# The first batch of a fused decoder layer on one core: load order, preparation and the place of the cross attention keys

### What does this kernel compute?

```python
def exterior(p1, p2):
    parts = [p1[..., i] * p2[..., j] - p1[..., j] * p2[..., i] for i, j in _PAIRS]
    L = jnp.stack(parts, axis=-1)
    n = jnp.maximum(jnp.linalg.norm(L, axis=-1, keepdims=True), 1e-12)
    return L / n
...
write_lines, read_lines = exterior(w1, w2), exterior(r1, r2)   # w1..r2: projections of x, [B, T, H, 4]
Jw = jnp.einsum('bthi,ij->bhtj', write_lines, _J6)
outer = Jw[..., :, None] * Jw[..., None, :]
M_causal = jnp.cumsum(outer, axis=2)
rd_M = jnp.einsum('bhti,bhtij->bhtj', rd, M_causal)             # rd: read_lines, heads first
bias = jnp.abs(jnp.einsum('bhti,bhsi->bhts', rd_M, Jw)) * bias_scale.reshape(1, H, 1, 1)
logits = jnp.where(mask, -jnp.inf, std_logits + bias)
attn = jax.nn.softmax(logits, axis=-1)
...
x = _layernorm(x + _L0_attn_ref(x, ...))
x = _layernorm(x + _L0_xattn_ref(x, ctx_768, ...))
x = _layernorm(x + _L0_ffn_ref(x, ...))
```

### What was edited?

x of batch 0 and columns 768 to 1023 of `wall` (those of the lines) are loaded first, and TensorE's first wait is for these. The value projection runs next to the line projection, the two projections of queries and keys come later, the last one behind the first moment. VectorE's preparation is cut in two: signs and weights behind the line chain, the rest at the end of "lead"; the 16 masks are written by ScalarE. In "lead" the norm's power becomes a square root on ScalarE and a reciprocal on VectorE. The bank counters start by a semaphore increment instead of small instructions. Batch 0's cross attention keys are made in steps 2 and 4 of the "first" self attention, with the wait for their weights and the scaling of `wq_s`.

```diff
     if lead:
-        return ([("gl", 0), ("proj", 0), ("proj", 1), ("take_gl", 0), ("lines", 0), ("lines", 1), ("lines", 2), ("norms", 0),
-                 ("take_proj", 0), ("take_proj", 1), ("vproj", 0)] + [("keys", c) for c in range(2)] +
-                [("take_v", 0), ("outer", 0), ("outer", 1), ("stage", 0), ("moment", 0), ("take_moment", 0),
-                 ("moment", 1), ("take_moment", 1)])
+        return [("gl", 0), ("vproj", 0), ("take_gl", 0), ("lines", 0), ("lines", 1), ("lines", 2), ("norms", 0), ("prep", 0),
+                ("take_v", 0), ("proj", 0), ("outer", 0), ("outer", 1), ("stage", 0), ("take_proj", 0), ("moment", 0),
+                ("take_moment", 0), ("proj", 1), ("take_proj", 1), ("moment", 1), ("take_moment", 1), ("prep", 1)]
     steps = []
...
         steps += [k for k in own.get(n, []) if cross_part or k[0] != "keys"]
+        if not cross_part:
+            steps += {2: [("keys", 0)], 4: [("keys", 1)]}.get(n, [])
         if next_part:
...
         prepared, prepared2, pooled = sem("prepared"), sem("prepared2"), sem("pooled")
-        setup = sem("setup")
+        setup, lines_in, masks_ready = sem("setup"), sem("lines_in"), sem("masks_ready")
         xt_loaded, xr_loaded, ctx_loaded = sem("xt_loaded"), sem("xr_loaded"), sem("ctx_loaded")
...
+            sp.dma_start(xp[:, :, 1:T + 1], xT[0, :, :].rearrange("(k p) t -> p k t", p=P)).then_inc(xt_loaded, 16)
+            sp.dma_start(wall_s[:, :, 768:1024], wall[:, 768:1024].rearrange("(k p) n -> p k n", p=P)).then_inc(lines_in, 16)
             sp.dma_start(cst[:, :], const).then_inc(loaded, 16)
             sp.dma_start(bias_s[:, :], bias).then_inc(loaded, 16)
-            sp.dma_start(wall_s[:, :, :], wall.rearrange("(k p) n -> p k n", p=P)).then_inc(loaded, 16)
-            sp.dma_start(xp[:, :, 1:T + 1], xT[0, :, :].rearrange("(k p) t -> p k t", p=P)).then_inc(xt_loaded, 16)
+            sp.dma_start(wall_s[:, :, 0:768], wall[:, 0:768].rearrange("(k p) n -> p k n", p=P)).then_inc(loaded, 16)
...
         def _(pe):
-            pe.wait_ge(loaded, 16 * 3)
-            pe.wait_ge(prepared, 5)
+            pe.wait_ge(lines_in, 16)
+            pe.wait_ge(setup, 1)
...
                 def proj(j):
+                    if u.s is None and j == 0:
+                        pe.wait_ge(prepared, 4)
                     o = d_free("g1", j)
...
                     mm.then_inc(d_ready, 1)
+                    if u.s is None and j == TT - 1:
+                        pe.drain().then_inc(xt_used, 1)
...
                 def vals_proj():
+                    if u.s is None:
+                        pe.wait_ge(loaded, 16 * 3)
                     o = d_free("vproj")
...
                     mm.then_inc(d_ready, 1)
-                    pe.drain().then_inc(xt_used, 1)
+                    if u.s is not None:
+                        pe.drain().then_inc(xt_used, 1)
...
+                    if u.x is None and p == 0:
+                        pe.wait_ge(prepared, 5)
+                        pe.wait_ge(masks_ready, 1)
                     act_took("t", 0, p // 2)
...
                     if n == 0:
-                        pe.wait_ge(ctx_loaded, 32 if u.s is None else 32 * u.s + 32)
+                        pe.wait_ge(ctx_loaded, 32 * u.s + 32)
                     o = a_free("k", 2 * n), a_free("k", 2 * n + 1)
...
                     elif name == "keys":
-                        if n == 0 and u.s is None:
+                        if n == 0 and u.x is None:
                             pe.wait_ge(loaded2, 16 * 12)
...
         def _(act):
-            act.wait_ge(loaded, 16 * 3)
-            for r in range(RA):
-                nc.scalar.copy(turn_a[:, r:r + 1], ident[:, 0:1]).then_inc(a_done, 1)
+            act.sem_inc(a_done, RA)
...
                 for name, n in u.steps:
-                    if name == "turn_heads":
+                    if name == "norms" and u.s is None:
+                        act.wait_ge(lines_asked, 1)
+                        nc.scalar.activation(rn[:, :], ss[:, :], ACT.Sqrt).then_inc(lines_done, 1)
+                    elif name == "prep" and n == 0:
+                        act.wait_ge(loaded, 16 * 3)
+                        act.wait_ge(setup, 3)
+                        for h in range(H):
+                            ins = nc.scalar.activation(mask_s[:, h, :], mask, ACT.Identity, scale=sgn[:, h:h + 1])
+                        ins.then_inc(masks_ready, 1)
+                    elif name == "turn_heads":
                         nc.scalar.copy(turned_to(u, 0, n), ready("t", 0, n)[:, :]).then_inc(a_done, 1)
...
                 for name, n in u.steps:
-                    if name == "norms":
+                    if name == "norms" and u.s is not None:
                         pool.wait_ge(lines_asked, u.n + 1)
...
             nc.vector.memset(ones[:, :], 1.0).then_inc(setup, 1)
-            dve.wait_ge(loaded, 16 * 3)
-            dve.wait_ge(setup, 1)
-            nc.vector.tensor_scalar(sgn[:, :], bscale, 0.0, 2.0, ALU.is_ge, ALU.mult).then_inc(setup, 1)
-            dve.wait_ge(setup, 2)
-            nc.vector.tensor_scalar(sgn[:, :], sgn[:, :], -1.0, None, ALU.add).then_inc(setup, 1)
-            dve.wait_ge(setup, 3)
-            sg3 = sgn[:, :].unsqueeze(2).to_broadcast([P, H, DH])
-            for w in (bqkv[:, 0:D], wall_s[:, 0, 0:D], wall_s[:, 1, 0:D]):
-                w3 = w.rearrange("p (h d) -> p h d", d=DH)
-                nc.vector.scalar_tensor_tensor(out=w3, in0=w3, scalar=float(DH) ** -0.5, in1=sg3,
-                                               op0=ALU.mult, op1=ALU.mult).then_inc(prepared, 1)
-            for r in range(RD):
-                nc.vector.memset(scratch[:, 3 + r:4 + r], 0.0).then_inc(d_done, 1)
-            for r in range(RO):
-                nc.vector.memset(scratch[:, 6 + r:7 + r], 0.0).then_inc(o_done, 1)
-            for h in range(H):
-                nc.vector.tensor_scalar(mask_s[:, h, :], mask, sgn[:, h:h + 1], None, ALU.mult)
-            nc.vector.tensor_scalar(nsgn[:, :], sgn[:, :], -1.0, None, ALU.mult)
-            tt(absb[:, :], bscale, sgn[:, :], ALU.mult)
-            nc.vector.tensor_copy(ident_b[:, :], ident)
-            tt(before_b[:, :], tri, ident, ALU.subtract)
-            nc.vector.tensor_copy(spare[:, :], spare0).then_inc(prepared, 1)
-            dve.wait_ge(prepared, 5)
+            dve.sem_inc(d_done, RD)
+            dve.sem_inc(o_done, RO)
+
+            def prepare():
+                dve.wait_ge(loaded, 16 * 3)
+                dve.wait_ge(setup, 1)
+                nc.vector.tensor_scalar(sgn[:, :], bscale, 0.0, 2.0, ALU.is_ge, ALU.mult).then_inc(setup, 1)
+                dve.wait_ge(setup, 2)
+                nc.vector.tensor_scalar(sgn[:, :], sgn[:, :], -1.0, None, ALU.add).then_inc(setup, 1)
+                dve.wait_ge(setup, 3)
+                sg3 = sgn[:, :].unsqueeze(2).to_broadcast([P, H, DH])
+                for w in (bqkv[:, 0:D], wall_s[:, 0, 0:D], wall_s[:, 1, 0:D]):
+                    w3 = w.rearrange("p (h d) -> p h d", d=DH)
+                    nc.vector.scalar_tensor_tensor(out=w3, in0=w3, scalar=float(DH) ** -0.5, in1=sg3,
+                                                   op0=ALU.mult, op1=ALU.mult).then_inc(prepared, 1)
+                tt(absb[:, :], bscale, sgn[:, :], ALU.mult)
+
+            def prepare_rest():
+                nc.vector.tensor_scalar(nsgn[:, :], sgn[:, :], -1.0, None, ALU.mult)
+                nc.vector.tensor_copy(ident_b[:, :], ident)
+                tt(before_b[:, :], tri, ident, ALU.subtract)
+                nc.vector.tensor_copy(spare[:, :], spare0).then_inc(prepared, 1)
+                dve.wait_ge(prepared, 5)
...
                     dve.wait_ge(lines_done, u.n + 1)
+                    if u.s is None:
+                        nc.vector.reciprocal(rn[:, :], rn[:, :]).then_inc(setup, 1)
+                        dve.wait_ge(setup, 4)
                     tt(rd[:, :, :], ll[:, 1, :, :],
...
                 for name, n in u.steps:
-                    if name == "take_proj":
+                    if name == "prep":
+                        (prepare_rest if n else prepare)()
+                    elif name == "take_proj":
                         proj(n)
...
                         queries()
-                    elif name == "keys" and n == 0 and u.s is None:
+                    elif name == "keys" and n == 0 and u.x is None:
                         dve.wait_ge(loaded2, 16 * 12)
...
```

### Where does the old version spend its time?

How to read it: one execution, slowest core, us unless ns; L and a number is a source line. 1 busy time by engine, 2 the same in 40 slices (tenths; PEclk the granted TensorE clock), 3 DMA queues, 4 the chain that set the end, 5 groups by cost and what they waited for, 6 DMA issues and landing times.

```text
span 1051.4 us, 18507 instructions
## 1 busy us (share of the span) xinstructions
PE 899.7 (86%) x6447; PEld 641.0 (61%) x6447; DVE 659.7 (63%) x2131; ACT 446.2 (42%) x1477; POOL 309.3 (29%) x298
## 2 busy tenths in 40 slices
PE   4798998999889999989998999899989977999700
PEld 2556675667566666756675667566766666888600
DVE  4565876587658666776676667666754844233267
ACT  0272655256435643563456445535662510233200
POOL 1440022333032404140504060406004105477701
PEclk9979999999999999999999999999999989999855
DMA  9970000100020002000200010001001034789373
GB/s 262 381 283 21 16 2 1 59 19 2 1 76 2 2 2 76 2 1 2 76 2 1 21 56 2 1 11 56 1 2 41 1 126 117 227 284 299 108 288 115
DMA packets 51384, 79.93 MB, mean 76 GB/s; under 512 B 7696, under 2 KB 40016, under 8 KB 51296
## 3 DMA queue, kind: packets, MB, share of 16 engines
q1 hardware_dynamic: 40800, 53.55, 16.0%
q0 software_dynamic: 8192, 16.82, 4.5%
q10 hardware_dynamic: 2304, 8.39, 2.2%
HBM read 43.05 MB, written 35.72 MB: 75 GB/s over the span
## 4 chain that ended last, share of the span: by engine, by line
PE 53%; POOL 16%; DVE 15%; issue 7%; ACT 5%; DMA 3%; DVEq 0%; ACTq 0%; POOLq 0%; SPq 0%
POOL rn L1065 7%; PE bank L699 7%; POOL by_token L1118 6%; PE bank L685 5%; PE bank L743 5%; PE bank L714 4%; PE bank L585 4%; PE bank L652 4%; PE bank L754 3%; PE bank L569 3%; PE bank L618 2%; DVE abnl L1296 2%; ACT prpt L958 2%; PE bank L539 2%; DVE nm L1351 2%
## 5 line engine op out<-in xcount | busy, mean ns | idle before, releaser
L1065 POOL TENSOR_TENSOR rn<-ss,powers 128x64 f32<-128x64 f32 x8 | 84.6, 10576 | 248.6 <-DVE ss L1256 248.6
L958 ACT ACTIVATE prpt<-bank,nm 128x256 f32<-128x256 f32 x256 | 117.7, 472 | 89.6 <-DVE nm L1351 89.6
L949 ACT ACTIVATE prpt<-abnl,nm 128x128 f32<-128x128 f32 (+1 forms) x256 | 113.3, 444 | 35.8 <-DVE nm L1296 35.8
L1351 DVE TENSOR_REDUCE nm<-bank 128x2 f32<-128x512 f32 x128 | 82.3, 684 | 62.1 <-PE bank L699 61.4
L1296 DVE CUSTOM_DVE_ANT_0 abnl<-abnl,bank,nsgn 128x128 f32<-128x128 f32 (+1 forms) x256 | 91.5, 410 | 0.3
L969 ACT ACTIVATE abnl<-bank 128x384 f32<-128x384 f32 x128 | 55.6, 486 | 72.3 <-PE bank L589 71.2
L699 PE MATMUL bank<-kt,abnl 64*128 64x256 f32 x512 | 72.6, 401 | 12.9 <-ACT prpt L958 8.1
L1507 DVE COPY prpt<-bank 128x512 f32<-128x512 f32 x128 | 81.7, 679 | 0.0
L603 PE MATMUL bank<-cst,prpt 128*128 128x128 f32 x384 | 58.4, 284 | 17.7 <-DVE stage L1136 14.4
L714 PE MATMUL bank<-cst,prpt 128*128 128x128 f32 x512 | 71.7, 280 | 0.9
L699 PEld LDWEIGHTS bank<-kt,abnl 64*128 64x128 f32 x512 | 45.2, 186 | 42.6 <-ACT prpt L958 31.4
(11 more groups left out here) (204 smaller groups left out, 1787.2 us busy)
## 6 DMA issues: line engine op xcount, KB each, us to landing
slots<-zero SPq DMA_DIRECT2D x16, 512.0 KB, 5.9
by_token<-zero SPq DMA_DIRECT2D x16, 512.0 KB, 5.6
prpt<-wgu SPq DMA_DIRECT2D x32, 256.0 KB, 3.2
stage<-wdn SPq DMA_DIRECT2D x32, 128.0 KB, 3.5
abnl<-slots SPq DMA_DIRECT2D x16, 256.0 KB, 3.8
wall_s<-slots SPq DMA_DIRECT2D x16, 256.0 KB, 4.6
prpt<-by_token ACTq DMA_DIRECT2D x8, 512.0 KB, 5.2
ct<-ctxT SPq DMA_DIRECT2D x16, 192.0 KB
```

The lines of the kernel that those rows point to most:

```text
L949: ins = nc.scalar.activation(pr[:, h % RING, cols], nl[:, h % RING, cols], ACT.Exp, bias=nm[:, h % RING, j:j + 1], scale=-1.0, accum_out=r ...
L958: ins = nc.scalar.activation(pr[:, h % RING, j * T:(j + 1) * T], o[:, j * T:(j + 1) * T], ACT.Exp, bias=nm2[:, h % RING, j:j + 1], scale=1 ...
L1065: pool.tensor_tensor(rn[:, :], ss[:, :], powers[:, :], ALU.pow).then_inc(lines_done, 1)
L1351: nc.vector.tensor_reduce(nm2[:, h % RING, :], bank[u.a_bank("s", h)][:, :].rearrange("p (j t) -> p j t", j=TT), X, ALU.max, negate=True). ...
```

### What were the times without the change?

| what | value |
|---|---|
| time, median of 3 runs | 1055.81 us (1054.74 to 1057.22) |
| the profiled execution: its own time, its span | 1053.32 us, 1051.4 us |
| busy: PE, DVE, ACT, POOL | 86%, 63%, 42%, 29% |
| the chain that ended last: PE, POOL, DVE, issue, ACT, DMA | 53%, 16%, 15%, 7%, 5%, 3% |
| mean granted TensorE clock | 0.955 |
| POOL power L1065, 8 times | 84.6 us busy, 10576 ns each |

### What happened to the run time?

Faster: a run takes 0.62% less time than it did.

| | before | after |
|---|---|---|
| time, median of 5 runs each | 1055.71 us (1053.75 to 1057.22) | 1049.70 us (1047.94 to 1050.64) |
| ratio to before | | 0.9938, 95% interval 0.9918 to 0.9959 |
| the profiled execution: its own time, its span | 1053.32, 1051.4 us | 1050.28, 1048.4 us |
| busy PE | 899.7 us | 903.1 us |
| POOL power, count and busy | 8, 84.6 us | 7, 74.0 us |

A forecast was written before the change was run, and what follows sets the result against it. The first batch's serial chain to the head turns (42.47) was taken to bound the start. Turns 14.5 us earlier, less 5.5 for keys and 1.3 for a table load, net about 7.5: 1048.5 us, between 1043 and 1054.

The forecast's parts named there:

- The load term: First batch's preparation: line projections start once x and a quarter of wall_s are in, estimated at 5, saving about 10.7 us.
- The power term: First batch's norms: square root and reciprocal with a table load, some 2 us, replace GpSimd's 10.57, saving another 8.5.
- What interleaving gives back: Before the head turns: projections, values and sign work once beside the power interleave with line and moment chain, returning about 4.5 us.
- The keys: Batch 0's two keys steps leave the power's shadow for a self attention with TensorE already busy; 5 to 6 us return.
- The table load: ScalarE needs another table for the exponentials, costing 1.3 us more.
- The clock: TensorE's granted clock, called the loose term: between 55 and 60 it was granted at half in the kernel before.
- the way to a slower kernel: Sparser TensorE start leaves a longer half-clock stretch; keys 11.4 us, another 12 lost in self attention, about 1059 us; slower: 0.05.

### Why was the prediction right, and where its terms were not?

The forecast was 1048.5 us, and 1049.7 were measured. Its mechanism holds: the first batch's preparation is a serial chain, shortening it brings the first self attention forward (forecast 14.5 us, measured 16.8), and roughly half of that is given back, most of it because the keys no longer run in the shadow of the GpSimd power. That the total came within 1.2 us is partly luck: 2.3 us more were gained at the head turns than forecast, and 3.7 more were lost behind them.

**The main cause, with its numbers.** The head turns start 16.8 us earlier (25.68 against 42.47). The line projections start 11.4 earlier (4.36 against 15.74). This has two parts. Loading x and the line columns first gives 5.3: with them loaded last, and the rest of the change kept, the projections started at 9.68. The other 6.1 are mainly the preparation of signs, weights and masks on VectorE, which stood between the landing of the weights (10.34) and the projections (15.74); no run put this back alone. Square root and reciprocal in place of the power give 8.1: from the start of VectorE's last step ahead of it to the first product with the norms is 2.86 us instead of 10.93, although it now holds the sign and weight preparation too. The stretch from there to the head turns is 2.7 longer, 9.25 against 6.56, because projections that lay beside the power now share it. Of these 16.8 us, 10.5 are lost before the query projection; 6.3 remain there. The medians differ by 6.0, but the likeness of the two numbers says little: the profiled executions differ by 3.0 in all, as the lead shrinks to 4.6 by the head turns of batch 2 and to 4.1 by batch 7. Undoing parts singly shows the gains of the power and of the load order: with the power back on GpSimd the kernel took 1056.5 us and nothing of the gain was left; with x and the line columns loaded last, 1053.7 us. Moving the keys alone, in the kernel before, made it slower: 1065.2 us, a ratio of 1.0073 (1.0045 to 1.0102).

**The load term** was forecast at 10.7 and measured at 11.4, within what one profile can tell: with only the keys moved in the kernel before, the same transfer of the weights landed at 8.25 us instead of 10.34. **The power term** was forecast at 8.5 and came out at 8.1, with another split: the 2 us were to hold a table load. The trace shows the load for the first activation at 0.81, long before it is needed, so the square root took 0.26 us alone.

**What interleaving gives back** was forecast at 4.5, though the four pieces named for it add up to 3.9, and measured at 2.7 in the longer stretch, with some preparation hidden in the 2.86 us. The head turns came at 25.7, not 28. This was the first term mis-sized, to the good.

**The keys** were forecast at 5.5. From the head turns to the end of self attention step 2 the kernel after takes 20.4 us (25.68 to 46.06) and the kernel before 17.4 (42.47 to 59.83); these 3.0 are the wait for x, 2.0, and about 1 of the table load. Then come the keys, 7.5 us net: 6.3 for the first step (46.06 to 52.34: 0.63 waiting for the scaling of the query weights, 4.93 of matmuls at half clock, the rest a copy and issue), 2.8 for the second, and 1.5 back because the two score steps between them ran mostly at full clock (with the projection behind them 8.1 us in place of 9.6). At full clock the two steps would be 5.6 us of matmuls, which is what the forecast had; it left out the half clock of the first (2.1), the wait for the scaling (0.6) and the copy that is now in the open (0.7). This was the second term mis-sized, to the bad.

**A step that was missing** is the wait for batch 1's x. Once the head turns ended at 29.4, TensorE stood 2.0 us until the transfer issued at 23.09 had landed (31.4). With the chain longer again, in both kernels that undo a gain, the wait was gone. That is why 5.7 us at the turns became 3.7 at the queries with the late load, and, together with the table load that was absent there, why 9.1 became 6.3 with the power back.

**The table load** for the exponentials was forecast at 1.3 and took 1.28 in the chain (35.62 to 36.90), of which about 1 is left two steps later. The Trainium skill, ScalarE: Activation LUTs, section "What ACT_TABLE_LOAD costs", gives about 1283 ns for the load and about 1380 ns for a drain, some 2.66 us for each switch. This trace agrees with the first figure (1.28 us) and shows no drain: the first exponential starts at 36.91, and the measured 1.28 us is the price here.

**The clock** was called the loose term, and it was. The stretch at half clock did not grow with the thinner start (13.7 us in both, from 37 to 51, before from 51 to 65), so the way to a slower kernel did not come about. Its price of 1059 us did not follow from its terms either: 5.7 for keys at half clock and 12 more in self attention, on top of 1048.5, make 1066. But the clock does decide what the keys cost. With ten of twelve matmuls of each keys step left out, 5.7 us less work, the queries came only 2.1 us earlier once x's earlier landing is taken off: the stretch lasted until 57 instead of 51, and the two score steps between the keys steps took 9.75 us instead of 6.15, which is the missing 3.6. With the keys right behind the head turns the queries started at the same time (89.7; TensorE waited 2.0 us ahead of them for the scaling of the query weights in place of x), and with the keys in steps 8 and 9 of the self attention the time was 1051.6 us; in both the first keys step ran mostly at half clock, 4.6 us. So the price is not only that of the place or of the matmuls' own time. How they share the 7.5 us is not settled: the runs show that they trade against each other. A changed kernel with the keys still beside the first preparation, which would price their move there directly, was not run.

The Trainium skill, TensorE: Matmul & The Clock Gate, section "What's actually happening", says in short that the throttled state is the default and activity releases it. The traces agree: with the keys gone from the power's shadow TensorE idled from 30 to 35 and was granted 0.50, where the kernel before, busy with the keys, had 1.00.

### What carries over to other kernels?

Shorten a serial start in the order in which things wait: first what the first matmul needs, then the slow instruction in the middle. Then ask what had been hiding in the shadow that is taken away, because it comes back at the next busy engine, here as 7.5 of 16.8 us. And look at the first transfer behind the chain: batch 1's x was issued at 27.50 and landed after 2.9 us in the kernel before, nearly 16 us ahead of its use at 46.15, and in the changed kernel it came 2.0 us late.

Work taken from TensorE near a half-clock stretch can be worth less than its busy time: here 5.7 us of matmuls less brought 2.1, because the stretch grew from 13.7 to 20.5 us. Judge such a cut at a point well behind the stretch, where the clock is full again.

### What did the runs show of the hardware?

- A power with exponent -0.5 on GpSimd over 128x64 float32 took 10.55 to 10.59 us each time; a square root of the same tile on ScalarE took 0.26 and the reciprocal on VectorE 0.54.
- The table load ahead of ScalarE's first activation ran at 0.81 us, ahead of that activation's only wait, and cost nothing; the one in the middle of the work took 1.28 us. It does not always go first: with the power back on GpSimd the first activation stands behind two waits, and its load ran only at 14.05 us, when both were over.
- The record of the granted clock reads 1.00 from the start of every profile, yet the first matmuls do not run at that speed: four matmuls of 192 columns take 1.65 us at 4.36 us in the changed kernel and 0.92 at 31.41.
- A half-clock stretch of 13.7 us came behind the start of the first self attention in five of the eight kernels profiled; one had 10.2 us (the power back on GpSimd), and two had 20.5 (the keys cut, and the keys in steps 8 and 9).
